# Graph layers on eight cores: filler products on TensorE, edge mask by VectorE, turns laid out anew

## The chip, the cores and the metric

The program runs on one Trainium2 chip, on all 8 of its cores at once. Each core works alone on its own two graphs; nothing is exchanged between cores. The metric is the device time of the slowest core in microseconds (us). Cores 0 to 3 lie on one die, 4 to 7 on the other.

## What is computed

There are 16 graphs of 512 nodes with 128 features, and an adjacency of zeros and ones. Four layers follow each other, each on the normalized and rectified sum so far, and each is added to that sum.

```python
h = jnp.maximum(_layernorm(x, axis=-1), 0.0)
x = x + _L0_gnn_ref(h, adj, L0_gnn_W, L0_gnn_a)          # attention, 1 head, mask adj == 0
h = jnp.maximum(_layernorm(x, axis=-1), 0.0)
x = x + _L1_gnn_ref(h, adj, L1_gnn_W, L1_gnn_b, L1_gnn_a)  # attention, 4 heads, mask adj == 1
h = jnp.maximum(_layernorm(x, axis=-1), 0.0)
x = x + _L2_gnn_ref(h, adj, ...)                          # sigmoid of products chosen by the edge's kind
h = jnp.maximum(_layernorm(x, axis=-1), 0.0)
x = x + _L3_gnn_ref(h, adj, ...)                          # 3 rounds of a gated cell over A = (adj != 0)
```

The last layer is the only one that uses the matrix A as numbers: in each round every node sums the states of its neighbours, `einsum('bst,bsd->btd', A, m)`.

## The kernel before

A core holds two graphs, called A (the first, bank names ending in 0) and B (the second, bank names ending in 1). Every array of 512 nodes is cut into C = 4 blocks of 128 rows. All the work of a graph is written as a list of named steps for each engine (`VECTOR_STEPS`, `SCALAR_STEPS`, `TENSOR_STEPS`, `GPSIMD_STEPS`), and the table `TURNS` says how many steps an engine takes from one graph before it turns to the other. Each engine works through its own merged list strictly in order; a step that waits for a semaphore holds up all that stands behind it on that engine. The four engines meet through semaphores alone. Nothing else sets the order.

The stages of one graph, with the lines of the profile:

- Head, once for both graphs. TensorE runs 11 products of a matrix of ones (`warm_up`, L854), then three small products of the attention vectors (`head_products`, L859 to L862). Then come the transposes of the first normalized input (`turn_rows`, L879), the spread of the logits over all nodes (`spread_of`, L889), the logits' other half (L937), bias products (L866, L867), three products of the gate weights (L870), and then the transposes of graph B.
- First attention (units 0 to 3). VectorE makes masks (L653), a masked maximum per block (L618) and logits (L628). ScalarE takes the exponentials (L417). TensorE transposes the probabilities (L899), ScalarE copies them out (L426), TensorE sums the values (L911), and VectorE adds the result to the input (L677).
- A norm (`stats`, `aggr`, `var`, `norm`, `rows`). VectorE makes the statistics (L588, L594, L602), GpSimd the power -1/2 (L352, `rstd`) and, for the second and third norms, one more product (L355, `lift`); there ScalarE then writes the normalized rows (L433), and TensorE transposes them (L879). For the first and fourth norms VectorE writes the rows itself (L609).
- Second attention: 16 units (4 heads by 4 blocks) of the same form, so 32 maxima, 32 logits, 32 exponentials and 32 groups of transposes for both graphs. One mask for all blocks is made ahead of it (`mask1`, L680). TensorE also computes the values (L951, L954), the sums (L923) and their transposes (L965). VectorE scales and joins the sums (L732, L737) and takes their statistics.
- Third layer: four products of 128x512 (L970, steps `z`), copied out by ScalarE, bent by VectorE (L765, steps `h`), tanh on ScalarE, masked by VectorE (L772, steps `w`), and 4 x 4 products (L996, steps `w` on TensorE), after which VectorE forms the sum (L776, `x3`).
- Gated rounds: three rounds for each graph. TensorE multiplies by the edge matrix (L1037, L1040) and by the gate weights (L1010, L1011, L1013), and the other engines bend and mix.

The edge matrix of the last layer is made by GpSimd: the step `edges` (L356 to L362) is four instructions of 128x512 for a graph, int32 in, one number per edge out. In GpSimd's list it stands behind `lift` of B's second norm (graph A) and behind `relu2` of graph A (graph B), so ahead of the third norm's `rstd` of A and of B. TensorE waits for all four with the first product of the gated rounds (L1034, `edges_ready`).

In `turn_rows` TensorE waits for the normalized rows (`hn_ready`) and does nothing meanwhile.

## Time and profile before

| What | us |
|---|---|
| Median of 3 runs | 176.06 |
| Lowest and highest of these | 175.51, 177.21 |
| The profiled execution, its own time | 175.86 |
| Its span (slowest core, core 3) | 174.1 |
| Spans of cores 0 to 3 | 173.1, 173.0, 170.4, 174.1 |
| Spans of cores 4 to 7 | 170.6, 173.2, 173.7, 173.1 |

A span runs from the first to the last instruction of a core. The profiled execution took 1.76 us more than the span of its slowest core. Times in the rows are counted from the start of the core's own span. A row of the timeline gives the start, the time from the start of the first to the end of the last instruction that the row merges, engine, line, operation, output and inputs, shapes and count; the bracket at its end is the idle time of the engine just before it and what ended that. "PEclk" is the clock that TensorE was granted, 1.00 being 2.4 GHz and 0.50 being 1.2 GHz; ahead of the first change that a core's record holds it reads 1.00 whatever the clock was.

### The profile page before, as it was taken

The page shows a single profiled execution, that of the slowest core. Times are in us where ns is not written, and L with a number is a line of the kernel's source. Part 1 is how long each engine was busy: PE and PEld are TensorE (multiplying, and loading weights), DVE is VectorE, ACT ScalarE, POOL GpSimd, SP SyncE. Part 2 cuts the span into 40 slices and gives each one's busy share as a digit, 9 for nine tenths or more (in the row PEclk, how much of TensorE's full clock was granted, in tenths as well). Part 3 has the DMA queues.
Part 4 walks back from the last instruction along what each step waited for, and adds up shares of the span by engine and source line. Part 5 has one row for each costly group of instructions (what it writes and reads, how often), then busy time and mean ns, then how long its engine had stood idle before and what let it go on. Part 6 is the DMA issues. An engine that isn't in the chain of part 4 may idle for free.

```text
span 174.1 us, 2649 instructions; the slowest of 8 cores (170.4 to 174.1 us)
## 1 busy us (share of the span) xinstructions
PE 134.8 (77%) x881; PEld 97.6 (56%) x881; DVE 134.3 (77%) x400; ACT 111.6 (64%) x235; POOL 50.2 (29%) x52
## 2 busy tenths in 40 slices
PE   6438989793948867586687678497899899999941
PEld 2035749683624635465555443492788687888830
DVE  0088997968899999999999635739977786776683
ACT  3002259998268778799999976716638665575730
POOL 2043000089899200000000499513041220221100
PEclk9965579999985899789999999969999999999996
DMA  4999910000000000000000000000000000000004
GB/s 75 224 303 308 309 66 4 0 0 2 0 0 0 2 0 4 0 0 4 0 4 0 4 4 0 0 2 4 0 0 0 0 4 0 0 0 0 2 0 121
DMA packets 4622, 6.28 MB, mean 36 GB/s; under 512 B 256, under 2 KB 2304, under 8 KB 4608
## 3 DMA queue, kind: packets, MB, share of 16 engines
q1 hardware_dynamic: 4464, 5.84, 11.4%
q10 hardware_dynamic: 144, 0.27, 1.0%
q8 instruction: 7, 0.11, 0.3%
q14 instruction: 7, 0.06, 0.1%
HBM read 5.58 MB, written 0.52 MB: 35 GB/s over the span
## 4 chain that ended last, share of the span: by engine, by line
DVE 38%; PE 37%; POOL 8%; ACT 6%; issue 5%; DMA 5%; POOLq 0%; DVEq 0%
DVE probs L628 11%; DVE probs L618 11%; DMA xin<-in_x 5%; PE bank L1010 4%; PE bank L1013 4%; PE bank L1011 4%; POOL edges L361 4%; PE bank L996 4%; PE bank L1037 3%; PE bank L1040 3%; POOL rstd L352 2%; PE bank L870 2%; PE bank L911 2%; PE bank L879 2%; PE bank L889 2%
## 5 line engine op out<-in xcount | busy, mean ns | idle before, releaser
L899 PE MATMUL bank<-ident,probs 128*128 128x128 f32 x160 | 25.4, 287 | 12.6 <-ACT probs L417 12.5
L352 POOL TENSOR_TENSOR rstd<-var_eps,power 128x4 f32<-128x4 f32 x8 | 10.5, 1311 | 74.9 <-DVE var_eps L602 74.9
L628 DVE SCALAR_TENSOR_TENSOR probs<-spread,s_lift,probs 128x512 f32<-128x512 f32 x40 | 30.4, 767 | 0.0
L417 ACT ACTIVATE probs<-probs,shift 128x512 f32<-128x512 f32 x40 | 29.0, 726 | 1.3 <-DVE shift L647 1.3
L899 PEld LDWEIGHTS bank<-ident,probs 128*128 128x128 f32 x160 | 18.1, 146 | 19.5 <-issue 9.8
L618 DVE CUSTOM_DVE_ANT_0 probs<-spread,mask 128x512 f32<-128x512 f32 x40 | 27.5, 710 | 1.7 <-ACT spread L409 1.7
L426 ACT ACTIVATE pT<-bank 128x512 f32<-128x512 f32 x40 | 23.4, 602 | 1.6 <-PE bank L899 1.5
L361 POOL TENSOR_SCALAR edges<-adj_i 128x512 fp32r<-128x512 int32 x8 | 16.6, 2099 | 0.0
L403 ACT ACTIVATE hT<-bank 128x512 f32<-128x512 f32 x8 | 4.8, 595 | 13.9 <-PE bank L879 13.9
L889 PE MATMUL bank<-hT,dst_rep 128*128 128x512 f32 x20 | 12.0, 710 | 1.4 <-ACT hT L403 1.4
L370 POOL TENSOR_TENSOR old_lo<-pT,old_hi 128x512 fp32r<-128x512 f32 x4 | 5.3, 1332 | 20.7 <-ACT old_hi L482 20.7
L996 PE MATMUL bank<-pT,probs 128*128 128x128 f32 x64 | 9.7, 311 | 2.0 <-DVE probs L772 1.9
L879 PE MATMUL bank<-ident,hn 128*128 128x128 f32 x32 | 6.4, 332 | 6.0 <-ACT hn L433 3.8
L588 DVE BATCH_NORM_STATS2 stats<-xin 128x6 f32<-128x128 f32 x16 | 4.1, 286 | 8.9 <-DMA xin<-in_x 8.8
L409 ACT ACTIVATE spread<-bank 128x512 f32<-128x512 f32 x10 | 6.0, 597 | 7.8 <-PE bank L889 7.8
L996 PEld LDWEIGHTS bank<-pT,probs 128*128 128x128 f32 x64 | 9.1, 225 | 3.2 <-DVE probs L772 3.1
L911 PE MATMUL bank<-values,pT 128*128 128x128 f32 x64 | 8.6, 281 | 2.3 <-DVE x L677 2.2
L879 PEld LDWEIGHTS bank<-ident,hn 128*128 128x128 f32 x32 | 4.3, 166 | 9.4 <-ACT hn L433 5.1
L923 PE MATMUL bank<-pT,values 128*32 128x128 f32 x256 | 9.5, 294 | 0.0
L911 PEld LDWEIGHTS bank<-values,pT 128*128 128x128 f32 x64 | 7.7, 191 | 3.0 <-DVE x L677 2.6
L463 ACT ACTIVATE probs<-bank 128x512 f32<-128x512 f32 x8 | 4.8, 596 | 6.0 <-PE bank L970 6.0
L923 PEld LDWEIGHTS bank<-pT,values 128*32 128x32 f32 x256 | 7.0, 116 | 2.2 <-issue 1.6
(148 smaller groups left out, 319.2 us busy)
## 6 DMA issues: line engine op xcount, KB each, us to landing
adj_i<-in_adj SPq DMA_DIRECT2D x8, 256.0 KB, 8.6
adjt_i<-in_adj_t SPq DMA_DIRECT2D x2, 1024.0 KB, 12.3
weights_sb<-in_weights SPq DMA_DIRECT2D x1, 579.0 KB, 9.2
xin<-in_x SPq DMA_DIRECT2D x2, 256.0 KB, 8.2
out<-pT SPq DMA_DIRECT2D x2, 256.0 KB, 2.4
weights_sb<-in_weights ACTq DMA_DIRECT2D x1, 261.0 KB, 6.6
```

The source lines that it names most:

```text
L352: g.tensor_tensor(p.rstd[:], p.var_eps[:], power[:], op=ALU.pow).then_inc(p.rstd_ready, 1)
L361: g.tensor_scalar(p.edges[:, c, :], p.adj_i[:, c, :], 0.0, 1.0, ALU.is_equal, ALU.is_lt).then_inc(p.edges_ready, 1)
L417: s.activation(row, row, ACT.Exp, bias=p.shift[:, head, c:c + 1], accum_out=p.den[:, head, c:c + 1]).then_inc(p.probs_ready, 1)
L426: s.activation(p.pT[:, unit // 4 % 2, unit % 4, :], p.banks[unit % 2][:, :], ACT.Copy).then_inc(p.pT_copied, 1)
L618: last = v.tensor_tensor_reduce(out=p.probs[:, unit // 4 % 2, unit % 4, :], in0=p.spread[:, max(head - 1, 0), :], in1=mask[:, c, :], scale ...
L628: v.scalar_tensor_tensor(row, p.spread[:, max(head - 1, 0), :], p.s1_lift[:, head, c:c + 1], row, ALU.min, ALU.subtract, reverse1=True).th ...
L879: last = t.transpose(p.banks[0][:, c * P:(c + 1) * P], p.hn[:, c, :], ident[:])
L889: t.matmul(p.banks[head % 2 if head else 1][:, :], dst_rep[:, head, :], p.hT[:, :], start=True, stop=True).then_inc(p.dst_ready, 1)
L899: last = t.transpose(p.banks[unit % 2][:, j * P:(j + 1) * P], p.probs[:, unit // 4 % 2, unit % 4, j * P:(j + 1) * P], ident[:])
L911: last = t.matmul(p.banks[2 + c % 2][:, c * D:(c + 1) * D], p.pT[:, 0, c, j * P:(j + 1) * P], p.values[:, j, :], start=(j == 0), stop=(j = ...
L923: last = t.matmul(p.banks[3][part, c * P:(c + 1) * P], p.values[:, j, part], p.pT[:, (c + 1) % 2, h, j * P:(j + 1) * P], start=(j == 0), s ...
L996: last = t.matmul(p.banks[1][:, c * P:(c + 1) * P], p.sess[:, n, c * P:(c + 1) * P], p.hr[:, n, :], start=False, stop=(n == C - 1), skip_g ...
```

## The change

Four things change.

1. Filler products on TensorE. They are products of the ones matrix with itself, 128x512 in bfloat16, into a bank that is free there; nobody reads the result. 14 stand behind the head products. Around the transposes of the second norm stand 8 ahead and 4 behind, around those of the third norm 6 ahead and 3 behind, for each graph. Those ahead first wait until all four blocks of the sum are there (`x1_ready`, `x2_ready`).
2. The edge matrix is made by VectorE, in one instruction of 128x2048 for each graph (`!= 0`), right behind the step `rows2`, and no longer by GpSimd in four. TensorE waits for one count and not for four.
3. `TURNS` is laid out anew for all four engines.
4. `MASKS1`, which was 1, is written as 1.

```diff
+KEEP_WARM = {"heads": 14, "norm1": 8, "turned1": 4, "norm2": 6, "turned2": 3}
...
-    + norm(2, ["stats2_3"]) + ["rows2", "kinds", "h0", "h1", "w0", "h2", "w1", "h3", "w2", "w3", "x3"] + norm(3, ["stats3"])
+    + norm(2, ["stats2_3"]) + ["rows2", "edges", "kinds", "h0", "h1", "w0", "h2", "w1", "h3", "w2", "w3", "x3"] + norm(3, ["stats3"])
...
-GPSIMD_STEPS = ["var0", "var1", "edges", "var2", "relu2", "var3", "g0_old", "g1_old", "g2_old"]
+GPSIMD_STEPS = ["var0", "var1", "var2", "relu2", "var3", "g0_old", "g1_old", "g2_old"]
...
-        4, 3, 5, 2, 8, 1, 3, 7, 3, 3, 1, 2, 8, 3, 1, 12, 18, 2, 8, 3, 1, 2, 3, 1, 5, 5, 3, 1, 2, 2,
+        4, 3, 1, 3, 15, 5, 2, 3, 2, 5, 8, 4, 1, 10, 16, 2, 1, 1, 5, 1, 1, 1, 3, 1, 1, 1, 7, 6, 6, 3,
...
-                elif step == "edges":
-                    pool.wait_ge(p.mask0_ready, C)
-                    pool.wait_ge(p.mask1_ready, MASKS1)
-                    pool.wait_ge(p.count_ready, 1)
-                    for c in range(C):
-                        g.tensor_scalar(p.edges[:, c, :], p.adj_i[:, c, :], 0.0, 1.0, ALU.is_equal,
-                                        ALU.is_lt).then_inc(p.edges_ready, 1)
...
+                elif step == "edges":
+                    dve.wait_ge(p.mask0_ready, C)
+                    dve.wait_ge(p.mask1_ready, 1)
+                    dve.wait_ge(p.count_ready, 1)
+                    v.tensor_scalar(p.edges[:, :, :], p.adj_i[:, :, :], 0.0, None, ALU.not_equal).then_inc(p.edges_ready, 1)
...
+            def keep_warm(place, to):
+                for _ in range(KEEP_WARM[place]):
+                    t.matmul(to[:, :], ones_h[:], ones_h[:].unsqueeze(1).to_broadcast([P, C, P]), start=True, stop=True)
...
+                if n in NORMS_ON_SCALAR:
+                    pe.wait_ge((p.x1_ready, p.x2_ready)[n - 1], C)
+                    keep_warm(f"norm{n}", p.banks[3])
                 pe.wait_ge(p.hn_ready, n + 1)
                 for c in range(C):
                     last = t.transpose(p.banks[0][:, c * P:(c + 1) * P], p.hn[:, c, :], ident[:])
                 last.then_inc(p.hT_ready, 1)
+                if n in NORMS_ON_SCALAR:
+                    keep_warm(f"turned{n}", p.banks[3])
...
-                        pe.wait_ge(p.edges_ready, C)
+                        pe.wait_ge(p.edges_ready, 1)
...
             head_products()
+            keep_warm("heads", w_banks[1])
```

The first place is TensorE at the head, up to the spread of graph A (bank_1 is graph B's and still free). Before:

```order
L854 MATMUL bank_1<-ones_h 128x512 x11
L859 MATMUL bank_1<-weights_sb 128x2
L861 MATMUL bank_1<-a_heads,weights_sb 128x8
L862 MATMUL bank_1<-a_heads,b_rep 128x8
L879 MATMUL bank_0<-ident,hn 128x128 x4
L889 MATMUL bank_0<-hT,dst_rep 128x512
```

Now:

```order
L852 MATMUL bank_1<-ones_h 128x512 x11
L861 MATMUL bank_1<-weights_sb 128x2
L863 MATMUL bank_1<-a_heads,weights_sb 128x8
L864 MATMUL bank_1<-a_heads,b_rep 128x8
L856 MATMUL bank_1<-ones_h 128x512 x14
L884 MATMUL bank_0<-ident,hn 128x128 x4
L896 MATMUL bank_0<-hT,dst_rep 128x512
```

The 14 products (L856) stand ahead of the transposes of A's first normalized rows (L879 before, L884 now) and of all that follows them.

The second place is TensorE in the third layer, at B's third norm: the four groups of A's products `w` (L996 before, L1003 now), B's transposes between the first and the second of them, and then B's products `z`. Before:

```order
L992 MATMUL bank_0<-b_parts,ones_h 128x512
L996 MATMUL bank_0<-pT,probs 128x128 x4
L879 MATMUL bank_1<-ident,hn 128x128 x4
L996 MATMUL bank_0<-pT,probs 128x128 x12
L970 MATMUL bank_1<-pT,hT 128x512 x4
```

Now:

```order
L999 MATMUL bank_0<-b_parts,ones_h 128x512
L1003 MATMUL bank_0<-pT,probs 128x128 x4
L856 MATMUL bank_1<-ones_h 128x512 x6
L884 MATMUL bank_1<-ident,hn 128x128 x4
L856 MATMUL bank_1<-ones_h 128x512 x3
L1003 MATMUL bank_0<-pT,probs 128x128 x12
L977 MATMUL bank_1<-pT,hT 128x512 x4
```

Six fillers stand in the wait for B's rows, three between its transposes and A's remaining products.

The third place is VectorE at the end of the second attention: B's sums are scaled and joined (xin with bank_1 and x_1) while A enters the third layer (pT with hT, line L740 before and L733 now). Before:

```order
L713 RECIPROCAL rden<-den 128x4
L732 TENSOR_TENSOR xin<-bank_1,rden 128x128
L737 TENSOR_TENSOR xin<-x_1,xin 128x128
L740 TENSOR_SCALAR pT<-hT,weights_sb 128x512
L745 TENSOR_LOAD other_kinds
...
L762 MEMSET cell 128x1
L588 BN_STATS stats<-xin 128x6
L713 RECIPROCAL rden<-den 128x4
L732 TENSOR_TENSOR xin<-bank_1,rden 128x128
L737 TENSOR_TENSOR xin<-x_1,xin 128x128
```

Now:

```order
L725 TENSOR_TENSOR xin<-bank_1,rden 128x128
L733 TENSOR_SCALAR pT<-hT,weights_sb 128x512
L738 TENSOR_SCALAR edges<-adj_i 128x2048
L730 TENSOR_TENSOR xin<-x_1,xin 128x128
L581 BN_STATS stats<-xin 128x6
L706 RECIPROCAL rden<-den 128x4
L743 TENSOR_LOAD other_kinds
...
L760 MEMSET cell 128x1
L763 SCALAR_TENSOR_TENSOR probs<-probs 128x512
L725 TENSOR_TENSOR xin<-bank_1,rden 128x128
L730 TENSOR_TENSOR xin<-x_1,xin 128x128
```

A's edge matrix (L738) comes in behind A's `rows2`, and A's first bending step (L763) now stands ahead of B's last scaled block; B's joined block and its statistics stand behind the edge matrix.

## Rows read from the trace of the kernel before

**Rows 1.** The page: granted clock in 40 slices, and the chain that ended last by engine.

```profile
PEclk9965579999985899789999999969999999999996
...
DVE 38%; PE 37%; POOL 8%; ACT 6%; issue 5%; DMA 5%; POOLq 0%; DVEq 0%
```

**Rows 2.** Busy us in stretches of core 3: PE, PEld, DVE, ACT, POOL, PEclk, DMA.

```profile
6.40:12.90 6.50, 1.41 (x7) 1.44 (x8) 3.55 (x19) 0.00 (x0) 1.99 (x3) 0.80 0.97 265
12.90:24.00 11.10, 9.83 (x27) 6.04 (x27) 10.29 (x45) 3.11 (x7) 1.56 (x3) 0.50 0.84 269
...
46.00:99.00 53.00, 39.02 (x383) 26.04 (x381) 52.55 (x170) 45.81 (x113) 13.08 (x8) 0.90 0.01 1
...
127.00:167.00 40.00, 39.29 (x182) 31.41 (x181) 29.52 (x52) 24.00 (x41) 8.93 (x7) 1.00 0.00 1
```

**Rows 3.** Timeline of core 3, TensorE at the head.

```profile
1.33 4.87 PE L854 MATMUL bank<-ones_h 128*128 128x512 bf16 x11 [1.33 <-POOL ones_h L313]
...
12.76 1.09 PE L879 MATMUL bank<-ident,hn 128*128 128x128 f32 x4
...
14.54 2.07 PE L889 MATMUL bank<-hT,dst_rep 128*128 128x512 f32 x2 [0.69 <-ACT hT L403]
...
18.97 4.05 PE L870 MATMUL bank<-weights_sb 128*128 128x384 f32 x6
...
25.12 1.08 PE L889 MATMUL bank<-hT,dst_rep 128*128 128x512 f32 x2
```

**Rows 4.** Timeline of core 3, TensorE at graph A's second norm.

```profile
38.53 0.60 PE L899 MATMUL bank<-ident,probs 128*128 128x128 f32 x4
39.57 0.66 PE L879 MATMUL bank<-ident,hn 128*128 128x128 f32 x4 [0.44 <-ACT hn L433]
42.46 2.05 PE L911 MATMUL bank<-values,pT 128*128 128x128 f32 x16 [2.23 <-DVE x L677]
```

**Rows 5.** Timeline of core 1, TensorE at the same place and at the products w.

```profile
38.62 3.78 PE L911 MATMUL bank<-values,pT 128*128 128x128 f32 x16 [2.39 <-DVE x L677]
...
112.87 2.84 PE L996 MATMUL bank<-pT,probs 128*128 128x128 f32 x24
```

**Rows 6.** Timeline of core 3, GpSimd's edges of graph A and VectorE beside them.

```profile
48.50 0.69 DVE L618 CUSTOM_DVE_ANT_0 probs<-spread,mask 128x512 f32<-128x512 f32 x1
48.61 9.00 POOL L361 TENSOR_SCALAR edges<-adj_i 128x512 fp32r<-128x512 int32 x4
...
49.12 1.09 DVE L618 CUSTOM_DVE_ANT_0 probs<-spread,mask 128x512 f32<-128x512 f32 x1
```

**Rows 7.** Timeline of core 3 at the third norm of graph B, VectorE and GpSimd.

```profile
101.24 7.62 POOL L361 TENSOR_SCALAR edges<-adj_i 128x512 fp32r<-128x512 int32 x4
...
106.28 0.29 DVE L732 TENSOR_TENSOR xin<-bank,rden 128x128 f32<-128x128 f32 x1 [2.42 <-PE bank L965]
...
107.75 0.16 DVE L602 TENSOR_SCALAR var_eps<-moments 128x4 f32<-128x4 f32 x1
107.83 1.28 DVE L765 SCALAR_TENSOR_TENSOR probs<-probs 128x512 f32<-128x512 f32 x2
...
108.84 1.17 POOL L352 TENSOR_TENSOR rstd<-var_eps,power 128x4 f32<-128x4 f32 x1
```

**Rows 8.** VectorE's mask of 2048 columns: count, least, median and most ns, starts.

```profile
L680 DVE TENSOR_SCALAR mask<-adj_i x2: 1222/1373/1524, 40.3 to 45.9; 128x2048 bf16<-128x2048 int32 x2
```

**Rows 9.** Timeline of core 3, TensorE from the products w to the rounds.

```profile
110.02 1.16 PE L996 MATMUL bank<-pT,probs 128*128 128x128 f32 x8 [1.92 <-DVE probs L772]
...
112.36 0.86 PE L879 MATMUL bank<-ident,hn 128*128 128x128 f32 x4 [1.18 <-ACT hn L433]
...
113.01 4.31 PE L996 MATMUL bank<-pT,probs 128*128 128x128 f32 x24
...
133.74 1.09 PE L1037 MATMUL bank<-edges,state_hi 128*128 128x512 f32 x4
...
134.67 1.08 PE L1040 MATMUL bank<-edges,state_lo 128*128 128x512 f32 x4
```

More of the change, by code:

```diff
@@ L77 @@
     "vector": (
[3 rows of a table removed]
[3 rows of a table added]
     ),
     "scalar": (
[L83 to L84 removed]
+        2, 1, 2, 1, 6, 1, 1, 7, 1, 1, 6, 3, 2, 2, 2, 2, 15, 2, 4, 2, 1, 3, 9, 2, 2, 11, 1, 11, 1, 2,
+        1, 2, 1, 1, 5, 1, 2, 9, 6, 3, 2, 3, 2, 2, 2, 1, 1, 1, 2, 2, 2, 3, 3, 2, 1, 1, 1, 1, 1, 4,
     ),
     "tensor": (
[L87 to L88 removed]
+        3, 1, 1, 2, 1, 1, 7, 6, 1, 2, 5, 4, 2, 2, 11, 2, 2, 2, 7, 2, 1, 6, 1, 7, 1, 3, 1, 1, 1, 1,
+        4, 1, 3, 5, 1, 4, 6, 1, 1, 3, 1, 4, 3, 1, 4, 3, 1, 4, 5, 1, 2, 7, 1, 1,
     ),
     "gpsimd": (
[L91 removed]
+        1, 1, 1, 1, 2, 2, 2, 2, 1, 1, 1, 1,
     ),
@@ L834, in _ @@
                     gated(p, int(step[1]), step[3:], chain)
-                elif step[:6] in ("scaled", "joined") or step in ("rows2", "kinds", "x3") or step[0] in "hw":
+                elif step[:6] in ("scaled", "joined") or step in ("rows2", "edges", "kinds", "x3") or step[0] in "hw":
                     session(p, step, chain)
```

8 lines of the change are left out of this document (1 added, 7 removed), and 4 rows, old and new, of the table TURNS.

## The prediction, written before the changed kernel ran

> **What bounds the kernel now.** I read the chain that ended last and the granted clock first [rows 1]: VectorE holds 38% of the chain and TensorE 37%, GpSimd 8%, and the clock falls in five places: slices 2 to 5, 11 to 13, 16 and 17, 26, and the last (counted from 0, 4.35 us each). Then I read the stretches [rows 2]. From 12.90 to 24.00 TensorE works 9.83 of 11.10 us at 0.50, while it waits for little. From 46 to 99 VectorE is busy for 52.55 of 53.00 us: nothing that only helps another engine shortens that. From 127 to 167 TensorE is busy for 39.29 of 40.00 us at full clock. So there are three regimes: a slow TensorE at the head, a full VectorE in the second attention, a full TensorE in the rounds; between 99 and 127 the engines wait for each other in turn. Last I read the timeline at the places that the diff touches [rows 3 to 9]. Core 3 is the slowest and the sum is made for it, against the profiled execution's 175.86 us, which lies 0.2 us under the median of 176.06.
>
> **Head: 14 fillers.** A cold product of this kind took 4.87 / 11 = 0.44 us [rows 3]; a warm one of 512 columns takes (134.67 - 133.74) / 4 = 0.23 us from start to start [rows 9]. Before, the transposes followed the head products at 12.76 [rows 3]; now the fillers stand between, though the rows to transpose are ready. When does the clock rise? In the profile the 11 products of the warm-up ran for 4.87 us, and behind them the record shows a mean clock of 0.80 up to 12.90 [rows 2]: it was up when they ended and fell while TensorE waited. I take the same length of dense work, counted from the head products, which run for 1.4 us of the stretch before 12.90 [rows 2]: 8 fillers cold and 6 warm, 8 x 0.44 + 6 x 0.23 = 4.9 us. Given back is the cold work behind them: the spread took 2.07 us cold and 1.08 us warm [rows 3], a factor of 0.52, and of the 9.83 us [rows 2] that makes 9.83 x 0.48 = 4.7 us. Net +0.2 us. Ends: all fillers warm, 14 x 0.23 - 4.7 = -1.5 us; all cold and nothing given back, 14 x 0.44 = +6.2 us. VectorE's masks and B's first rows are moved ahead of the first maximum, so that it has work while it waits for the spread; I price this at nothing, as TensorE's gate products end the stage either way (if VectorE ended it, the spread's delay would show in the first exponential).
>
> **Second norm of A: 8 and 4 fillers.** On core 3 TensorE ends the transposes of B's fourth unit at 38.53 + 0.60 = 39.13, waits 0.44 us, transposes A's rows, and then waits 2.23 us for VectorE [rows 4]. The fillers fill just that: 39.13 + 8 x 0.23 + 0.66 + 4 x 0.23 = 42.55, against 42.46 before. VectorE's first sum of B, which ended the wait, comes earlier, since the mask of 2048 columns that took 1.52 us there [rows 8] is put behind it; the fillers take its place as what is late. Net +0.1 us. On core 1 the same 16 products took 3.78 us and not 2.05 [rows 4, 5], because the clock had fallen there; such cores win up to 1.7 us. The slowest one does not, so the sum gets nothing from it. Ends: 0 and +0.6 us, the fillers' excess if the idle 0.44 us were not there.
>
> **Second norm of B.** TensorE is cold there (slices 11 to 13 [rows 1]), but VectorE is full [rows 2]. Warm transposes and values come earlier for VectorE, which doesn't wait for them. Priced at nothing; if ScalarE turns out to set the pace, it is part of the gain below.
>
> **Edges off GpSimd.** The four instructions of graph A ran for 9.00 us beside the full VectorE, and a maximum that took 0.69 us undisturbed took 1.09 us [rows 6]; the timeline shows four such stretched instructions, one for each of GpSimd's. 4 x 0.40 = 1.6 us come back, in the stretch where VectorE sets the pace. Ends: 0, if ScalarE (45.81 of 53.00 us [rows 2]) takes the pace over; -4 us, if the new turns also feed ScalarE sooner and it uses up about a third of its 53.00 - 45.81 = 7.2 us of idle time. No row shows that they do, so I take -1.6.
>
> The same rows weigh a rule. The Trainium skill, page "SBUF — State Buffer", section "Who interferes with whom", says that a VectorE instruction with two inputs in SBUF and a GpSimd instruction that reads SBUF exclude each other for the whole instruction. By that, VectorE would have stood still for all of GpSimd's undisturbed 7.62 us [rows 7], and the sum below would be 6.0 us lower. The trace disagrees on the size: between two stretched instructions VectorE's run at their usual length, so the loss is 0.40 us for each of GpSimd's and not its whole length. The measurement decides, and the rule's result gets no chance.
>
> **Edges on VectorE.** No row has this instruction. The nearest is the mask of 2048 columns with a two-byte output, 1.22 us at the least [rows 8]; from above, four undisturbed maxima of 512 columns, 4 x 0.69 = 2.8 us [rows 6]. I take 1.22, the same operation on the same input. For A it stands between `rows2` and B's joined block, with A's first bending step (1.28 / 2 = 0.64 us [rows 7]) moved in behind it. What is queued behind are B's last scaled blocks and its variance, for which GpSimd waits. VectorE idled 2.42 us ahead of the last scaled block [rows 7], and 1.22 + 0.64 = 1.86 us fit in. So nothing; from above 2.8 + 0.64 - 2.42 = +1.0 us. For B it stands where VectorE waits for TensorE's products `w`; nothing.
>
> **Third norm of B, then products w.** B's variance is there at 107.91, yet its `rstd` starts at 108.84, when GpSimd's edges have ended [rows 7]: 0.93 us go. What is late next are the fillers. The first group of `w` needs 8 x 2.84 / 24 = 0.95 us [rows 5], so it ends at 110.97; 6 fillers end at 112.35, just where B's transposes began before [rows 9], and the 0.93 us are not passed on. Transposes 0.66 [rows 4] and three fillers 0.7 lead to 113.7, and 24 warm products of 2.84 us [rows 5] in place of 4.31 [rows 9] end at 116.55; before, 113.01 + 4.31 = 117.32. Net -0.8 us. Ends: -2.2, if the first group moves up with the rest of the chain; +0.7, the three fillers, on a core whose clock was up there anyway.
>
> **Rounds.** TensorE is full before and after [rows 2]; the turns only exchange pieces. Nothing, within 0.5 us either way.
>
> **Sum:** 175.86 + 0.2 + 0.1 - 1.6 - 0.8 = 173.8 us.
>
> **Rivals.** (1) The head pays for the fillers. The mechanism: 14 cold products delay A's first transposes, and the clock has not risen when they end, so that the cold stretch is only moved back. For: the spacing in the warm-up stayed at 0.44 us to its last product. Against: the fall recorded behind it. Price +6.2 in place of +0.2: 179.8 us. It decides once the head costs 2.5 us more than it gives back; then 175.86 + 2.5 - 2.3 us of the other terms is the median again. (2) VectorE's 1.6 us go to a wait for ScalarE or TensorE, and the products `w` had been warm on the core that is now the slowest: 175.86 + 0.3 + 0 - 0.3 = 175.9 us. For: ScalarE's 86% of that stretch, and core 1's warm `w`. Against: VectorE's 99%. (3) The new turns and a steady clock give more than single rows show: -4 in place of -1.6 in the attention, 171.4 us. For: ScalarE's idle 7.2 us. Against: VectorE's work stays what it is.
>
> **How the numbers follow.** My forecast has 0.50, rival 1 has 0.10, rival 2 has 0.20 and rival 3 has 0.20. Its own range runs from 172.5 to 175.2, from the head all warm to the edges at their upper price. Runs of this kernel differ by about 1% (175.51 to 177.21), so under 1% counts as no change: faster means under 174.3 us. That is rival 3 and about three quarters of the forecast's share, 0.59 with a little of rival 2; slower is rival 1, 0.10; the rest, 0.31, is the same. The range takes in rivals 2 and 3 with their spread and leaves rival 1 out at its full price: 171.0 to 177.0.
>
> **What would show it.** Right: the granted clock rises before or within A's gate products, which then take about half of 4.05 us [rows 3]; no maximum of 1.09 us beside GpSimd; `rstd` of B's third norm directly behind its variance; 24 products `w` in some 2.9 us; VectorE's new edges near 1.2 us, hidden. Wrong: fillers at 0.44 us to the last one and the first exponential several us later; VectorE's stretch from the values of A to A's third variance as long as before; B's last scaled block waiting behind the edges.

## The result, and the profile after

The changed kernel took 174.32 us (median of 4 executions, 173.61 to 174.98), the kernel before 176.05 beside it: a ratio of 0.9894, interval 0.9854 to 0.9934. Run again with the experiments it took 174.45 us, 0.9929 (0.9905 to 0.9953). So it is faster by 0.7 to 1.1%. Medians below are over all executions; the ratios and the clock column of the table leave out those in which one die ran behind the other at a lower clock, or that took over 1.5% longer than the kernel's fastest, and where the profiled execution was such a one, no stages are read from it. Below, cold means a granted clock of 0.50 and warm one of 1.00.

The page of the changed kernel: the granted clock in 40 slices (4.32 us each) and the shares of the chain that ended last.

```profile
PEclk9855999999999999579999999999999999999995
...
PE 37%; DVE 31%; ACT 13%; POOL 8%; DMA 4%; issue 4%; DVEq 0%; ACTq 0%; POOLq 0%
```

Against [rows 1], which are core 3's and not core 1's, the fall in slices 11 to 13 is gone (before, all eight cores fell between 49 and 59 us; now none does), and so is the one in slice 26. One stays, in slices 16 and 17; the head is cold in slices 1 to 3 in place of 2 to 5, and the end as before. VectorE holds 31% of the chain in place of 38%, ScalarE 13% in place of 6%.

Busy time in the stretches of core 1, the slowest of this execution; the columns are those of [rows 2].

```profile
12.90:24.00 11.10, 9.92 (x37) 4.94 (x35) 7.95 (x31) 3.08 (x7) 1.38 (x3) 0.79 0.72 247
47.00:96.00 49.00, 36.06 (x351) 24.47 (x350) 48.44 (x163) 43.85 (x106) 3.15 (x5) 0.93 0.00 1
```

From 12.90 to 24.00 the mean clock is 0.79 in place of 0.50. In the second attention VectorE is as full as before (48.44 of 49.00 us), while GpSimd is busy for 3.15 us in place of 13.08.

The head on the same core, TensorE's timeline:

```profile
1.34 3.85 PE L852 MATMUL bank<-ones_h 128*128 128x512 bf16 x11 [1.34 <-POOL ones_h L313]
10.76 0.56 PE L861 MATMUL bank<-weights_sb 128*128 128x2 f32 x2 [5.58 <-DVE b_rep L547]
...
12.04 5.94 PE L856 MATMUL bank<-ones_h 128*128 128x512 bf16 x14
17.81 0.60 PE L884 MATMUL bank<-ident,hn 128*128 128x128 f32 x4
19.10 1.12 PE L896 MATMUL bank<-hT,dst_rep 128*128 128x512 f32 x2 [0.69 <-ACT hT L396]
...
21.40 2.10 PE L872 MATMUL bank<-weights_sb 128*128 128x384 f32 x6
```

And the fillers' row on core 6 of the same execution, with the warm-up ahead of it:

```profile
1.34 4.88 PE L852 MATMUL bank<-ones_h 128*128 128x512 bf16 x11 [1.34 <-POOL ones_h L313]
...
8.39 3.18 PE L856 MATMUL bank<-ones_h 128*128 128x512 bf16 x14
```

The reader is to see two things. The gate products (L872) took 2.10 us and not 4.05, the spread (L896) 1.12 and not 2.07 [rows 3]: the clock is up behind the fillers. But on core 1 the 14 fillers took 5.94 us, 0.42 us each, so that it rose only as they ended, while on core 6 the same 14 took 3.18 us, all warm. The warm-up's 11 products, too, took 3.85 us on core 1 and 4.88 on core 6. Core 1, where the clock rose sooner, then waited 5.58 us (the bracket of its next row, L861), and had lost it again.

The second norm of A and the third norm of B on core 1, TensorE's timeline:

```profile
39.31 1.89 PE L856 MATMUL bank<-ones_h 128*128 128x512 bf16 x8
41.03 0.60 PE L884 MATMUL bank<-ident,hn 128*128 128x128 f32 x4
41.47 1.03 PE L856 MATMUL bank<-ones_h 128*128 128x512 bf16 x4
42.33 1.11 PE L918 MATMUL bank<-values,pT 128*128 128x128 f32 x8
...
109.50 1.16 PE L1003 MATMUL bank<-pT,probs 128*128 128x128 f32 x8 [1.78 <-DVE probs L770]
110.50 1.46 PE L856 MATMUL bank<-ones_h 128*128 128x512 bf16 x6
111.79 0.60 PE L884 MATMUL bank<-ident,hn 128*128 128x128 f32 x4
112.23 0.81 PE L856 MATMUL bank<-ones_h 128*128 128x512 bf16 x3
112.88 2.84 PE L1003 MATMUL bank<-pT,probs 128*128 128x128 f32 x24
```

In [rows 5] the same 16 sums stood behind a wait of 2.39 us and took 3.78 us; now TensorE goes on without a wait and the sums are warm. The 24 products w (L1003) took 2.84 us, as on the warm core of [rows 5]; the nine fillers (L856) leave no idle time between the first eight and the rest.

The edges, and what stands behind them, on core 1: VectorE's rows, and under the last "..." line GpSimd's.

```profile
102.28 1.22 DVE L738 TENSOR_SCALAR edges<-adj_i 128x2048 fp32r<-128x2048 int32 x1
...
105.90 0.29 DVE L725 TENSOR_TENSOR xin<-bank,rden 128x128 f32<-128x128 f32 x1 [0.24 <-PE bank L972]
...
107.37 0.16 DVE L595 TENSOR_SCALAR var_eps<-moments 128x4 f32<-128x4 f32 x1
...
107.61 1.40 POOL L352 TENSOR_TENSOR rstd<-var_eps,power 128x4 f32<-128x4 f32 x1 [5.91 <-DVE var_eps L595]
```

The new instruction takes 1.22 us. The last scaled block (L725) then waits 0.24 us, for TensorE and not for VectorE; in [rows 7] it waited 2.42. `rstd` starts at 107.61, 0.08 us after the variance ends; before, 0.93 us passed.

To see all cores at once I cut each core's timeline at six events: VectorE's first statistics (x has landed), the first exponential, VectorE's first values of A, B's third variance, A's `x3`, and the last output. The table gives the mean over eight cores of each stretch, from the profiled executions; the clock is the mean granted clock of all cores, over the executions that the ratio holds.

| Kernel | Ratio to before (interval) | Head | First attention | Second attention | Third layer | Rounds | Clock |
|---|---|---|---|---|---|---|---|
| before | 1 | 16.41 | 22.86 | 61.13 | 8.47 | 53.92 | 0.917 |
| changed, first profile | 0.9894 (0.9854–0.9934) | 17.58 | 21.27 | 59.86 | 8.46 | 54.13 | – |
| changed, second (e5) | 0.9929 (0.9905–0.9953) | 17.72 | 21.23 | 59.78 | 8.47 | 54.02 | 0.958 |
| no head fillers (e1) | 0.9893 (0.9864–0.9922) | 17.04 | 21.50 | 59.62 | 8.46 | 53.88 | 0.942 |
| no norm fillers (e2) | 1.0016 (0.9973–1.0059) | | | | | | 0.936 |
| edges on GpSimd (e3) | 0.9988 (0.9966–1.0010) | 17.25 | 21.61 | 61.09 | 8.84 | 53.74 | 0.956 |
| fillers before the head (e4) | 0.9911 (0.9875–0.9948) | 16.61 | 22.94 | 59.66 | 8.46 | 53.91 | 0.948 |
| no third-norm fillers (e6) | 0.9901 (0.9858–0.9944) | 17.31 | 21.27 | 59.88 | 7.56 | 53.89 | 0.955 |
| second-norm fillers alone (e7) | 0.9848 (0.9805–0.9892) | | | | | | 0.940 |
| new turns alone (e8) | 1.0091 (1.0059–1.0123) | | | | | | 0.907 |
| fillers alone, old turns (e9) | 1.0172 (1.0138–1.0205) | 18.36 | 21.92 | 62.01 | 8.60 | 53.75 | 0.958 |
| two fillers per unit (e10) | 0.9884 (0.9857–0.9911) | 16.78 | 21.42 | 60.21 | 7.98 | 53.85 | 0.953 |
| two, and nine at the first unit (e11) | 0.9952 (0.9926–0.9978) | 16.76 | 23.22 | 60.03 | 7.76 | 53.90 | 0.971 |
| fitted (e12) | 0.9759 (0.9712–0.9807) | 16.94 | 21.31 | 59.62 | 7.32 | 53.82 | 0.959 |

From before to changed the means add up to 17.58 - 16.41 + 21.27 - 22.86 + 59.86 - 61.13 + 8.46 - 8.47 + 54.13 - 53.92 = -1.48 us: the head pays 1.2, the first attention (it holds A's second norm) wins 1.6, the second attention 1.3, the third layer nothing. The arrival of x lies ahead of the first event and is not in these sums (4.9 to 8.8 us before, from core to core).

### The profile page after: what moved, and what is told of

Its sections match the earlier page's. It is cut to its first block, busy times and chain, and to the rows that moved or that the text cites. A ratio compares the mean times of both kernels' runs of the same rounds, so it can differ in the third digit from the quotient of the medians.

```text
span 172.8 us, 2755 instructions; the slowest of 8 cores (168.3 to 172.8 us)
## 1 busy us (share of the span) xinstructions
PE 139.2 (81%) x937; PEld 99.0 (57%) x937; DVE 136.7 (79%) x402; ACT 112.5 (65%) x235; POOL 34.1 (20%) x44
## 3 DMA queue, kind: packets, MB, share of 16 engines
HBM read 5.58 MB, written 0.52 MB: 35 GB/s over the span
## 4 chain that ended last, share of the span: by engine, by line
PE 37%; DVE 31%; ACT 13%; POOL 8%; DMA 4%; issue 4%; DVEq 0%; ACTq 0%; POOLq 0%
DVE probs L611 9%; DVE probs L621 9%; PE bank L856 5%; PE bank L1020 5%; PE bank L1017 4%; PE bank L1018 4%; ACT probs L410 4%; DMA xin<-in_x 4%; PE bank L1003 3%; ACT pT L419 3%; PE bank L1044 3%; PE bank L1047 3%; POOL rstd L352 2%; PE bank L977 2%; POOL gates_lo L346 2%
## 5 line engine op out<-in xcount | busy, mean ns | idle before, releaser
L410 ACT ACTIVATE probs<-probs,shift 128x512 f32<-128x512 f32 x40 | 28.8, 720 | 1.5 <-DVE shift L640 1.5
L621 DVE SCALAR_TENSOR_TENSOR probs<-spread,s_lift,probs 128x512 f32<-128x512 f32 x40 | 29.5, 743 | 0.0
L906 PEld LDWEIGHTS bank<-ident,probs 128*128 128x128 f32 x160 | 18.9, 149 | 18.2 <-ACT pT L419 10.1
L611 DVE CUSTOM_DVE_ANT_0 probs<-spread,mask 128x512 f32<-128x512 f32 x40 | 27.0, 683 | 1.8 <-ACT spread L402 1.7
L352 POOL TENSOR_TENSOR rstd<-var_eps,power 128x4 f32<-128x4 f32 x8 | 10.3, 1287 | 88.6 <-DVE var_eps L595 88.5
L856 PE MATMUL bank<-ones_h 128*128 128x512 bf16 x56 | 16.3, 438 | 0.0
L896 PE MATMUL bank<-hT,dst_rep 128*128 128x512 f32 x20 | 10.1, 610 | 0.7 <-ACT hT L396 0.7
L856 PEld LDWEIGHTS bank<-ones_h 128*128 128x128 bf16 x56 | 6.2, 113 | 7.0 <-issue 3.9
L1003 PE MATMUL bank<-pT,probs 128*128 128x128 f32 x64 | 8.3, 280 | 1.9 <-DVE probs L770 1.8
L1003 PEld LDWEIGHTS bank<-pT,probs 128*128 128x128 f32 x64 | 7.6, 191 | 3.2 <-DVE probs L770 3.0
L884 PE MATMUL bank<-ident,hn 128*128 128x128 f32 x32 | 5.0, 279 | 3.6 <-DVE hn L602 1.6
```

Of the source, the lines that this page charges most:

```text
L352: g.tensor_tensor(p.rstd[:], p.var_eps[:], power[:], op=ALU.pow).then_inc(p.rstd_ready, 1)
L410: s.activation(row, row, ACT.Exp, bias=p.shift[:, head, c:c + 1], accum_out=p.den[:, head, c:c + 1]).then_inc(p.probs_ready, 1)
L611: last = v.tensor_tensor_reduce(out=p.probs[:, unit // 4 % 2, unit % 4, :], in0=p.spread[:, max(head - 1, 0), :], in1=mask[:, c, :], scale ...
L621: v.scalar_tensor_tensor(row, p.spread[:, max(head - 1, 0), :], p.s1_lift[:, head, c:c + 1], row, ALU.min, ALU.subtract, reverse1=True).th ...
L856: t.matmul(to[:, :], ones_h[:], ones_h[:].unsqueeze(1).to_broadcast([P, C, P]), start=True, stop=True)
L896: t.matmul(p.banks[head % 2 if head else 1][:, :], dst_rep[:, head, :], p.hT[:, :], start=True, stop=True).then_inc(p.dst_ready, 1)
```

## The experiments

My theory after the result: the norm fillers and the move of the edges are the gain, the head's fillers are a loss, and the turns are neutral. The rival: the fillers at the head keep the clock up for what follows, or the turns themselves are the gain. Each edit is against the changed kernel unless it says otherwise.

**e1: no fillers at the head.**

```diff
-KEEP_WARM = {"heads": 14, "norm1": 8, "turned1": 4, "norm2": 6, "turned2": 3}
+KEEP_WARM = {"heads": 0, "norm1": 8, "turned1": 4, "norm2": 6, "turned2": 3}
```

> The changed kernel without the 14 fillers behind the head products; all else stays. Theory: these fillers run at 0.40 us each on nearly every core (5.9 us on core 1 of the changed kernel) and give back only some 4.0 to 4.6 us (rows of A to the end of the gate products 5.69 us in place of 9.6 to 10.3), so the head pays 1.2 us net. Without them: the gate products take about 4.05 us again, the first exponential comes 16.0 to 17.0 us after the first statistics (17.4 to 18.1 with them on the cores whose x lands late), everything behind is unchanged, and the time is about 173.1 us, 1.2 below the changed kernel. Rival: the fillers buy a clock that stays up later (the cold stretch at 38 to 46 us of the kernel before went because of them): then the second norm of A takes 22.5 to 24 us from the first exponential to B's first values again (21.2 to 21.4 now) and the time is 174.5 to 176.

Measured: 173.57 us. The head went from 17.6 or 17.7 to 17.0 us, and the gate products were cold on all cores (9.86 to 10.26 us from A's rows to their end; 5.69 in the changed kernel). First exponential to first values was 21.2 to 21.4 us on six cores and 22.1 on two, so the rival gets a small part. The fillers do not pay for themselves at the head; in the total the intervals of this kernel and of the changed one overlap, so its 0 to 0.4% is not resolved. On cores 1, 3 and 4 the first exponential waited 0.5 to 1.1 us for VectorE's last step ahead of it (`shift`), where before it followed ScalarE's own work on seven cores: the new turns put B's rows and masks ahead of A's maxima, which without fillers come later for it (core 1: the spread is there at 13.6 us, the first maximum starts at 17.9).

**e2: no fillers at the norms.**

```diff
+KEEP_WARM = {"heads": 14, "norm1": 0, "turned1": 0, "norm2": 0, "turned2": 0}
```

> The changed kernel without the fillers at the second and third norms (8, 4, 6 and 3 a graph); the 14 at the head stay. Theory: the norm fillers are what keeps the clock up at 38 to 46 us and at the products w; without them first exponential to the first values of B takes 22 to 24 us on some cores (21.2 to 21.4 now) and the last 24 products w of B 3.5 to 4.3 us on some cores, so that the slowest core needs 1 to 2 us more: 175.3 to 176.3. Rival: the head fillers and the new turns already do this, and the norm fillers only add their own time (six and three of 0.23 us on the path of B's third norm, eight and four on A's second): then the time is 173.3 to 174.3.

Measured: a ratio of 1.0016, 0.9 to 1.2% over the changed kernel's two. The ratio rests on five of twelve executions (median 175.76 us); the median of all is 176.91. The theory holds: without these the change is worth nothing.

**e3: edges back on GpSimd**, in four instructions a graph, with GpSimd's block of the kernel before; VectorE's step `edges` does nothing.

```diff
-GPSIMD_STEPS = ["var0", "var1", "var2", "relu2", "var3", ...]
+GPSIMD_STEPS = ["var0", "var1", "edges", "var2", "relu2", "var3", ...]
...
-        1, 1, 1, 1, 2, 2, 2, 2, 1, 1, 1, 1,
+        1, 1, 1, 1, 3, 3, 2, 2, 1, 1, 1, 1,
...
-                    v.tensor_scalar(p.edges[:, :, :], p.adj_i[:, :, :], 0.0, None, ALU.not_equal).then_inc(p.edges_ready, 1)
+                    pass
```

> The changed kernel with the edges back on GpSimd in four instructions a graph; fillers and new turns stay, and VectorE does nothing in that step. Theory: four VectorE instructions of the second attention are stretched by 0.40 us each again, and B's third rstd waits for GpSimd by some 0.9 us again; from the values of A to A's third variance comes back by 0.7 to 1.6 us (59.5 on most cores now, 60.7 before), and the time is 174.3 + 1.0 to 2.0 = 175.3 to 176.3. Rival: the new turns, not the edges, shortened this stretch, and the wait of rstd is hidden behind the fillers: no change, 174.0 to 174.6.

Measured: 175.34 us, 0.9988; the theory holds. The second attention took 61.09 us (60.6 on the five cores whose clock did not fall on the path, against 59.45 in the changed kernel), the third layer 8.84 in place of 8.46. Timeline of its core 4, VectorE, and under the last two "..." lines GpSimd:

```profile
48.25 1.10 DVE L628 SCALAR_TENSOR_TENSOR probs<-spread,s_lift,probs 128x512 f32<-128x512 f32 x1
49.27 0.68 DVE L618 CUSTOM_DVE_ANT_0 probs<-spread,mask 128x512 f32<-128x512 f32 x1
...
49.96 0.74 DVE L628 SCALAR_TENSOR_TENSOR probs<-spread,s_lift,probs 128x512 f32<-128x512 f32 x1
50.62 1.09 DVE L618 CUSTOM_DVE_ANT_0 probs<-spread,mask 128x512 f32<-128x512 f32 x1
...
45.73 9.03 POOL L361 TENSOR_SCALAR edges<-adj_i 128x512 fp32r<-128x512 int32 x4
...
97.27 7.59 POOL L361 TENSOR_SCALAR edges<-adj_i 128x512 fp32r<-128x512 int32 x4
104.83 1.31 POOL L352 TENSOR_TENSOR rstd<-var_eps,power 128x4 f32<-128x4 f32 x1
```

Of two maxima (L618) one takes 0.68 and the next 1.09 us, of two logits (L628) one 1.10 and the next 0.74; the same core has two more stretched rows in that stretch, small ones (0.45 us in place of 0.15, and 0.31 in place of 0.16). Four stretches go with the four instructions of GpSimd, as [rows 6] had it; together they are 1.2 us, and 1.1 us came back. B's `rstd` starts when the edges end, at 104.83, with the variance there since 103.65; but of that 1.2 us only 0.4 reach `x3`.

**e4: the head's fillers moved ahead of the head products**, into TensorE's wait for x.

```diff
-WARM_UP = 11
+WARM_UP = 22
+KEEP_WARM = {"heads": 0, "norm1": 8, "turned1": 4, "norm2": 6, "turned2": 3}
```

> The changed kernel with the 14 head fillers moved ahead of the head products: the warm-up is 22 products long in place of 11, in time in which TensorE waits for x and the constants (it is idle from 6.2 to 7.7 us on cores whose x lands early and to 10.8 on the others). Theory: the clock is up when the head products start, at least on the cores with the longer wait, and nothing is paid: the rows of A are transposed some 1.3 us behind the first head product in place of 6 to 7, the gate products take 2.1 us, and the head is then set by VectorE (the first exponential no earlier than about 16.0 us after the first statistics): 1.2 to 1.6 us less than the changed kernel, 172.7 to 173.1. Rival: the clock needs the products right up to the work behind them, or the 22 are cold to the last (they end at 11.0 us) and delay the cores whose x lands early by up to 3.3 us: then the head is as in the run without fillers or later, 173.1 to 175.

Measured: 174.38 us. The theory missed. Core 0, on which x landed early, and core 1, on which it landed late, TensorE's timelines, with ScalarE's first exponential (L410) on core 0:

```profile
1.33 7.27 PE L852 MATMUL bank<-ones_h 128*128 128x512 bf16 x22 [1.33 <-POOL ones_h L313]
...
13.63 2.10 PE L872 MATMUL bank<-weights_sb 128*128 128x384 f32 x6
...
21.24 0.72 ACT L410 ACTIVATE probs<-probs,shift 128x512 f32<-128x512 f32 x1 [2.74 <-DVE shift L640]
...
24.61 1.92 PE L918 MATMUL bank<-values,pT 128*128 128x128 f32 x8
```

```profile
1.33 7.21 PE L852 MATMUL bank<-ones_h 128*128 128x512 bf16 x22 [1.33 <-POOL ones_h L313]
11.52 0.35 PE L861 MATMUL bank<-weights_sb 128*128 128x2 f32 x2 [2.97 <-DVE b_rep L547]
...
12.77 1.10 PE L884 MATMUL bank<-ident,hn 128*128 128x128 f32 x4 [0.44 <-DVE hn L602]
...
18.98 4.05 PE L872 MATMUL bank<-weights_sb 128*128 128x384 f32 x6
```

Both cores had the clock up by the end of the 22 products (7.2 us for 22). Core 0 went straight on and stayed warm up to the gate products (2.10 us). Core 1 waited 2.97 us, and the transposes behind that were cold (1.10 us), as were its gate products (4.05). And core 0 lost the clock later: its sums at 24.61 took 1.92 us for eight, against 1.06 warm. The first attention took 22.94 us in place of 21.2, more than the head had won (1.0 us). That loss stood in neither theory; that the products have to run right up to the work behind them stood in the rival, and core 1 bears it out. A filler early does not keep the clock up for the next wait. The head won only 1.0 us because VectorE now ends it: on core 0 the first exponential waits 2.74 us for `shift`, and on six cores it waits 0.5 to 3.3 us.

**e5: the changed kernel again.**

> The changed kernel itself, once more on the chip of this group of runs, so that the others stand against it on equal terms. Both theories: 174.0 to 174.8 us, 0.986 to 0.993 of the kernel before.

Measured: 174.45 us, in the table.

**e6: no fillers at the third norms.**

```diff
+KEEP_WARM = {"heads": 14, "norm1": 8, "turned1": 4, "norm2": 0, "turned2": 0}
```

> The changed kernel without the six and three fillers of the third norms alone; the 14 at the head and the eight and four of the second norms stay. Theory: on a core that is warm there these nine only cost time: from B's third variance to x3 of A 7.38 us in place of 8.46, so 1.1 us less; the clock is up there because the second norm's fillers kept TensorE dense earlier, so few cores run the products w cold (8.7 us): 173.1 to 173.6. Rival (that of the prediction): w is cold on the slowest core without them, 24 products in some 3.8 to 4.3 us in place of 2.84, and the time is 174.2 to 175.0.

Measured: 174.98 us, 0.9901; the ratio rests on five executions, whose median is 174.01. The third layer took 7.4 us on seven cores and 8.7 on core 1, and core 1 ended last by 2 us. So both were right on their cores, and the total moved little. TensorE on core 1, the last 24 products w, and on core 2, from the first eight on:

```profile
112.49 3.75 PE L1003 MATMUL bank<-pT,probs 128*128 128x128 f32 x24
```

```profile
104.89 1.16 PE L1003 MATMUL bank<-pT,probs 128*128 128x128 f32 x8 [1.78 <-DVE probs L770]
106.72 0.63 PE L884 MATMUL bank<-ident,hn 128*128 128x128 f32 x4 [0.67 <-ACT hn L426]
107.18 2.84 PE L1003 MATMUL bank<-pT,probs 128*128 128x128 f32 x24
```

Without fillers TensorE waits only 0.67 us there. Six fillers are 1.46 us and three behind 0.81: more than three times the wait. From start to start, B's transposes come 106.72 - 104.89 = 1.83 us after the first eight products here and 111.79 - 109.50 = 2.29 in the changed kernel, and the last 24 products 0.46 us after the transposes in place of 112.88 - 111.79 = 1.09. So the six cost 0.46 and the three 0.63 us, and 8.46 - 7.39 = 1.1 us are paid on a warm core. On a cold core 24 products take 3.75 in place of 2.84.

**e7: fillers at the second norms alone.**

```diff
+KEEP_WARM = {"heads": 0, "norm1": 8, "turned1": 4, "norm2": 0, "turned2": 0}
```

> The changed kernel with the fillers of the second norms alone (eight and four); head and third norms have none. Theory: the gains of the two leave-outs add up, 0.5 to 0.8 us at the head and 1.1 us at the third norm: 172.3 to 172.9. Rival: without the head's fillers the clock falls once more behind the attention of the first layer, or the slowest core runs w cold: 173.5 to 174.5.

Measured: 0.9848, that is 172.9 us against 175.56; but the ratio rests on three executions, and the median of all six is 174.35 us. That the gains add up is likely and not shown.

**e8: the new turns alone**, from the kernel of e3.

```diff
+KEEP_WARM = {"heads": 0, "norm1": 0, "turned1": 0, "norm2": 0, "turned2": 0}
```

> The new turns alone: no fillers anywhere, the edges on GpSimd in four instructions. Theory: the turns give nothing by themselves; the run without norm fillers came out 1.1 us over the kernel before though the edges were off GpSimd, so the new order lets TensorE's clock fall more often than the old one (50 to 59 us, 63 to 75) and here, without the edges' 1.0 us, the time is 176.5 to 178. Rival: the turns are neutral, as the prediction has it, and this is the kernel before in another order: 175.3 to 176.3. A third: the turns are the gain, 174 to 175.

**e9: all fillers in the old turns**, the kernel before with nothing else changed.

```diff
+KEEP_WARM = {"heads": 14, "norm1": 8, "turned1": 4, "norm2": 6, "turned2": 3}
...
+                if n in NORMS_ON_SCALAR:
+                    pe.wait_ge((p.x1_ready, p.x2_ready)[n - 1], C)
+                    keep_warm(f"norm{n}", p.banks[3])
...
+                if n in NORMS_ON_SCALAR:
+                    keep_warm(f"turned{n}", p.banks[3])
...
+            keep_warm("heads", w_banks[1])
```

> The kernel before with all fillers of the change (14, 8, 4, 6 and 3) and nothing else: old turns, edges on GpSimd. It differs from the run with the edges back on GpSimd (175.34 us, 0.9988 of before) in the turns alone. Theory: the turns cost 1.5 us without fillers (0.9 per cent over before) because in the new order TensorE's clock falls more often; once the fillers hold the clock the order matters little, and the time here is 174.8 to 175.6, 0.995 to 1.000. Rival: the new turns are worse in themselves, and the fillers on the old turns give the whole gain: 173.0 to 174.3. A third: the fillers do not fit into the old turns and sit on the path: 176 to 178.

Measured: e8 177.15 us, e9 178.62. With the kernel before and e3 this makes a square, all four with the edges on GpSimd: old turns 1 without and 1.0172 with fillers, new turns 1.0091 without and 0.9988 with. Each half of the change alone makes the kernel slower, and together they make it no slower; the fillers are worth 1.0% in the new turns and cost 1.7% in the old ones. For e9 both my theory (neutral turns) and the first rival fall; the third, that the fillers do not fit in, holds, with a time 0.6 us above its range. For e8 the theory's time holds (176.5 to 178 us). Where the misfit shows best is the head. VectorE on core 7 of e9, from its first maximum:

```profile
20.59 0.69 DVE L619 CUSTOM_DVE_ANT_0 probs<-spread,mask 128x512 f32<-128x512 f32 x1 [4.21 <-ACT spread L410]
...
22.15 1.11 DVE L610 TENSOR_SCALAR hn<-xin,moments,rstd 128x128 f32<-128x128 f32 x4
23.18 0.76 DVE L654 TENSOR_SCALAR mask<-adj_i 128x512 bf16<-128x512 int32 x2
```

And on core 1 of the changed kernel:

```profile
17.04 1.12 DVE L602 TENSOR_SCALAR hn<-xin,moments,rstd 128x128 f32<-128x128 f32 x4 [0.93 <-POOL rstd L352]
18.07 1.09 DVE L646 TENSOR_SCALAR mask<-adj_i 128x512 bf16<-128x512 int32 x3
20.89 0.69 DVE L611 CUSTOM_DVE_ANT_0 probs<-spread,mask 128x512 f32<-128x512 f32 x1 [1.73 <-ACT spread L402]
```

In the old turns VectorE waits 4.21 us for the spread that the fillers delay, and B's rows (`hn`) and masks come afterwards, ahead of the first exponential, which on all eight cores waits 1.38 us for VectorE's `shift`: the head takes 18.36 us in the mean. In the new turns they are done inside the wait, of which 1.73 us are left. e9 has the same mean clock as the changed kernel, 0.958, and is 2.4% slower. Why e8 loses is not shown: its mean clock is 0.907 against 0.917 before, which is in the direction of the theory, but no stages are read for it. Why the second attention of e9 is 0.9 us longer than before stays open as well.

**e10: fillers where TensorE waits in the second attention**, two ahead of each group of probability transposes.

```diff
+KEEP_WARM = {"heads": 0, "norm1": 8, "turned1": 4, "norm2": 0, "turned2": 0, "probs": 2}
...
+                if unit >= C:
+                    keep_warm("probs", p.banks[unit % 2])
                 pe.wait_ge(p.probs_ready, unit + 1)
```

> The changed kernel with fillers in other places: none at the head and the third norms, eight and four at the second norms as now, and two more ahead of each of the 32 groups of probability transposes of the second layer, where TensorE waits for ScalarE's exponentials (0.4 to 2.2 us each). Theory: these two (0.43 us) stand in idle time and keep the clock up from 60 to 115 us; no cold stretch at 60 to 80, values of A to B's variance about 59.3 on every core (59.4 to 61.5 in the run with second-norm fillers alone), no cold products w, 7.4 us to x3: 171.5 to 172.5. Rival: the clock falls at the same places in spite of 0.43 us more work in each, or the fillers delay the transposes VectorE and ScalarE live on: values of A to B's variance 60 to 63, 173 to 176.

**e11: the same with a longer warm-up and nine fillers ahead of each graph's first unit.**

```diff
+WARM_UP = 22
+KEEP_WARM = {"heads": 0, "norm1": 8, "turned1": 4, "norm2": 0, "turned2": 0, "probs": 2, "first": 9}
...
+                if unit == 0:
+                    keep_warm("first", p.banks[0])
```

> As the run with two fillers ahead of each group of probability transposes, with a warm-up of 22 products and nine fillers ahead of the first group of A and B in the first layer, where TensorE waited 2.5 to 3 us on the cores that were warm from the start in the run with 22. Theory: on these cores the clock no longer falls at 24 and 34 us (first exponential to the first values of B 21.2 to 21.4 in place of 23.8), and the head is 1 to 1.5 us shorter there; the cores whose x lands late stay cold at 12 to 23 us and set the end, so 171.0 to 172.3, up to 0.5 us under the run without it. Rival: B's nine fillers of 0.22 us delay B's transposes, or the clock falls all the same: 172.5 to 174.5.

Measured: e10 173.70 us, e11 175.01; both theories missed. In e10 the clock did hold from 23 to 108 us on all cores, but two fillers a unit were too many, as the rival had it: the second attention took 60.21 us against 59.62 in e1, and three cores still ran the products w cold (third layer 8.9 to 9.0 us there, 7.4 on the others). e11 missed for a reason that its rival gave, though its time is above the rival's range too: TensorE on core 2, and under it ScalarE,

```profile
25.65 2.10 PE L856 MATMUL bank<-ones_h 128*128 128x512 bf16 x9
27.59 0.60 PE L910 MATMUL bank<-ident,probs 128*128 128x128 f32 x4
...
28.23 0.60 ACT L419 ACTIVATE pT<-bank 128x512 f32<-128x512 f32 x1 [1.63 <-PE bank L910]
```

the nine fillers of A run up to 27.6 us with no idle time behind them, ScalarE waits 1.63 us for the transposes that they delay (L910), B's nine follow at 34.51, and the first attention is 1.8 us longer than in e10. It has the highest clock of all (0.971) and the time of a kernel with less.

**e12: each place gets what fits into its wait.**

```diff
+KEEP_WARM = {"heads": 0, "norm1": 8, "turned1": 4, "norm2": 3, "turned2": 0, "probs": 1}
...
+                if unit >= C:
+                    keep_warm("probs", p.banks[unit % 2])
                 pe.wait_ge(p.probs_ready, unit + 1)
```

> The changed kernel with its fillers sized to the idle time they stand in: none at the head, eight and four at the second norms, three ahead of the rows of the third norm (0.65 us, into the 0.67 us that TensorE waited there without fillers) and none behind them, and one (0.22 us) ahead of each group of probability transposes of the second layer. Theory: a filler costs nothing where TensorE waits anyway and holds the clock all the same: first exponential 16.0 to 17.5 us after the first statistics, values of A to B's variance 59.3 to 59.8 (60.2 with two a group), x3 7.4 us behind it on the cores that stay warm: 172.0 to 173.0, below the run without head fillers (173.6). Rival: one a group is too little, the clock falls between 60 and 80 us and again at the products w (8.7 to 9.0 us on some cores), and the slowest core gives 173.3 to 174.5, no better than the run without head fillers.

Measured: 171.96 us (171.32 to 172.77), 0.9759; the theory holds, with a time just under its range. It beats the kernel before by 2.4% and the changed one by 1.4 to 1.7%, with intervals apart. The granted clock on its page, and TensorE on core 1 (a unit of the second attention, then the products w):

```profile
PEclk9955589999999999999999999999999999999995
```

```profile
61.75 0.39 PE L856 MATMUL bank<-ones_h 128*128 128x512 bf16 x1
62.44 0.66 PE L908 MATMUL bank<-ident,probs 128*128 128x128 f32 x4 [0.31 <-ACT probs L410]
...
107.88 1.16 PE L1005 MATMUL bank<-pT,probs 128*128 128x128 f32 x8 [1.79 <-DVE probs L770]
108.87 0.81 PE L856 MATMUL bank<-ones_h 128*128 128x512 bf16 x3
109.61 0.66 PE L884 MATMUL bank<-ident,hn 128*128 128x128 f32 x4
110.11 2.84 PE L1005 MATMUL bank<-pT,probs 128*128 128x128 f32 x24
```

From slice 6 to the last but one (counted from 0) every slice reads 9. One filler (L856) takes 0.39 us from its start to its end (0.22 is the step from one to the next) and leaves 0.31 us of TensorE's wait ahead of the transposes, so next to nothing is delayed (second attention 59.6 to 59.8 us on every core, against 59.5 on the fastest cores of the changed kernel). Three fillers and the transposes follow each other without a gap, where e6 had 0.67 us of waiting. The third layer takes 7.32 us on all eight cores. What is left of the spread between cores goes with the arrival of x: on cores 1, 3, 5 and 6 the first statistics start at 7.7 to 8.0 us and their spans are 169.5 to 169.8, on the other four they start at 5.0 to 5.5 and the spans are 167.0 to 167.4.

## Why the prediction came out as it did

It said 173.8 us; 174.32 was measured, on the line that it had drawn between faster and the same (174.3). The total is near, but it is made of other terms than the prediction's.

- **Head, +0.2.** This term was mis-sized: about +1.2 (two other profiles with the same head, e3 and e6, have 17.25 and 17.31 us, some +0.9). Two steps of it failed. "8 fillers cold and 6 warm" held on one core: on six the 14 ran cold to the last or nearly so (5.2 to 6.0 us; 5.94 on core 1), on core 6 all were warm (3.18), and only core 5 took the 4.9 us that I had worked out. I had read a length for the cold part from one warm-up on one core. The Trainium skill, page "TensorE: Matmul & The Clock Gate", section "What's actually happening", warns against just this: the number of cold products changes from run to run and one should not fit to it. The trace agrees: 4.88 and 3.85 us for the same 11 products, 5.94 and 3.18 for the same 14. What is given back was priced at 4.7 us and is 4.0 in the mean (from A's rows to the end of the gate products 9.3 to 10.3 us before, 5.69 now). The second step was to price the new turns at nothing here, "as TensorE's gate products end the stage either way": in e1, e4 and e9 VectorE ends it on three, six and eight cores. What the turns are worth depends on the fillers. Without fillers they lengthen the head by 0.4 to 0.6 us (e1, e10, e12: 16.8 to 17.0), with them they shorten it by 0.6 to 1.1 (18.36 in e9 against 17.25 to 17.72). These are means over the eight cores of one execution each.
- **Second norm of A, +0.1.** The step that failed is the choice of the core. On core 3 the term is right (first attention 21.20 us before, 21.22 now), but core 3 was the one core of that profile that was warm there; the mean over the cores is -1.6, on core 1 -3.1. I had written "such cores win up to 1.7 us" and left it out, as the slowest core did not win it. That the fillers fit in needs the new turns: in e9, in the old ones, the first attention took 21.9 us on all eight cores, warm, 0.7 over the warm core of before. The slowest core of one execution is not the slowest of the next, and the end is set by whichever is hit.
- **Edges off GpSimd, -1.6.** -1.3 in the second attention, and e3 puts back 1.1 on cores that stay warm. The mechanism, one stretched instruction of VectorE for each of GpSimd, showed again in e3, with 0.15 to 0.41 us each. The Trainium skill, page "SBUF — State Buffer", section "Who interferes with whom", has a VectorE instruction with two inputs in SBUF and a GpSimd instruction that reads SBUF exclude each other for the whole instruction. The trace disagrees here: GpSimd's four instructions are 9.03 us long in e3, and taking them away won 1.3.
- **Edges on VectorE, 0.** 1.22 us, hidden; the wait behind it is 0.24 us, for TensorE.
- **Third norm of B, -0.8.** Right in direction only for cores that had been cold: 9.69 to 8.46, or -1.2. Warm cores paid 0.4 (8.06 to 8.46), and the mean is zero. The three fillers, priced at 0.7, cost 0.63; the step that failed is that the six just fill the wait: they overfill the 0.67 us that e6 shows and cost 0.46 more. That the 0.93 us of `rstd` would not be passed on was right for the most part: e3 loses 0.4.
- **Turns, 0.** This was the hidden step. Taken alone the turns cost 0.9%, and without them the fillers cost 1.7%. No term of the sum was a term for "both together".
- Rival 1 had the right place and half of the mechanism: the fillers were cold, but the clock had risen when they ended, so the price was 1 us and not 6. Of rival 2 the second half held (the third layer gave nothing), the first did not (the second attention gave 1.3 us). Rival 3's 4 us there did not come.
- The own range of 172.5 to 175.2 does not follow from the ends that it names: the head all warm gives 173.8 - 1.7 = 172.1, and the new edges at their upper price 173.8 + 1.0 = 174.8.

So the two largest errors, +1.0 at the head and -1.7 at A's second norm, had opposite signs, and with +0.8 at B's third norm, +0.3 at the edges and +0.2 in the rounds they add up to +0.6. That the sum held was luck: the parts that the prediction had right are the edges and the warm products behind the fillers, not the balance of the rest.

## What to carry to other kernels

Size a filler by the wait it stands in, from the trace of a kernel without it: up to the wait it costs next to nothing (e12), beyond it it costs its full step of 0.22 us on every core whose clock was up anyway (e6). Don't take the highest mean clock for the goal; 0.971 and 0.958 stood with slower kernels than 0.942. When each core's clock falls at its own time, price an edit on all cores and not on the one that happened to be last, and test the halves of a change together as well as alone.

## What the runs showed of the hardware that was not expected

- Cores that run the same instructions in one execution get the clock at different products: the 11 of the warm-up took 3.85 us on core 1 and 4.88 on core 6.
- A core that was warm lost the clock over a wait of 2.97 us and the sparse work behind it (e4, core 1), and a core that came warm out of the head lost it in the first attention (e4, core 0); so it matters where the fillers end, and not only how many they are.
- One product in each of 32 waits of the second attention was enough to hold the clock there on seven of eight cores (e12; core 0 fell from 66 to 69 us); without them it fell between 49 and 84 us on five to all eight cores of every profile in the table that has none there.
- What GpSimd does to VectorE depends on the instruction. Beside the four of the edges, 9.00 us long, VectorE lost 0.33 to 0.40 us for each; beside one instruction of 128x1536 (`gates_lo`, 3.45 us) a VectorE instruction of 128x4 (`alive`) took 2.78 us, where graph A's, which meets none, took 0.16 (before, core 3).
